# Loading the first expert tile's two register values at the end of the routing program, with three unread products there and the first three tiles outside the loop

**Trace summary.** One profiled execution on the slowest core, in us unless ns is written; L12 is line 12 of the kernel. 1 busy time (PEld: TensorE's weight loads), 2 busy tenths in 40 slices (PEclk: granted clock), 3 DMA queues, 4 the chain that ended last, 5 costly groups with the idle time before them and its releaser, 6 DMA issues. The chain is left out here.

```text
span 1113.4 us, 13362 instructions
## 1 busy us (share of the span) xinstructions
PE 1008.5 (91%) x3535; PEld 531.7 (48%) x3536; DVE 555.8 (50%) x1659; ACT 374.8 (34%) x1016; POOL 448.1 (40%) x567
## 2 busy tenths in 40 slices
PE   6788889999998969799938999999999999999995
PEld 6686555555544435335523444444444444444442
DVE  5645789899987788978982111111111111111111
ACT  2333777778765328748820000000000000000000
POOL 3843465456553010008715433443333333333331
PEclk9878999999999989999958999999999999999998
DMA  7320111110000331003758573464637355373332
GB/s 299 128 86 1 49 49 39 57 39 1 1 1 0 152 114 39 0 1 146 292 220 301 138 228 79 128 180 128 176 77 228 76 137 164 75 226 75 75 76 38
DMA packets 38463, 120.25 MB, mean 108 GB/s; under 512 B 6221, under 2 KB 9352, under 8 KB 38409
## 3 DMA queue, kind: packets, MB, share of 16 engines
q1 hardware_dynamic: 25592, 79.77, 19.6%
q0 software_dynamic: 12816, 39.86, 16.3%
HBM read 82.91 MB, written 36.70 MB: 107 GB/s over the span
## 5 line engine op out<-in xcount | busy, mean ns | idle before, releaser
L2091 PE MATMUL bank<-T,X 128*128 x1184 | 510.0, 594 | 4.4 <-issue 4.4
L2091 PEld LDWEIGHTS bank<-T,X 128*128 128x128 f32 x1184 | 225.5, 191 | 288.2 <-issue 288.2
L2136 DVE TENSOR_SCALAR X<-bank,col_p 128x512 f32<-128x512 f32 x37 | 27.8, 751 | 392.3 <-PE bank L2091 392.3
L2109 ACT ACTIVATE X<-bank,col_p 128x512 f32<-128x512 f32 x37 | 25.4, 687 | 494.4 <-PE bank L2091 494.4
L2045 POOL DMA_INDIRECT X<-x_nrm,col_s x152 | 145.8, 959 | 50.7 <-issue 46.2
L2054 POOL DMA_INDIRECT out_dram<-X,col_d x37 | 60.0, 1622 | 262.9 <-DVE X L2136 246.7
L479 POOL TENSOR_TENSOR rs<-ve,neg_half 128x4 f32<-128x4 f32 x36 | 37.5, 1041 | 116.9 <-DVE ve L960 116.9
L645 PE MATMUL bank<-nat,T 128*128 128x512 f32 x128 | 69.9, 676 | 10.5 <-issue 7.8
L826 ACT ACTIVATE M<-X,T 128x256 bf16<-128x256 f32 x152 | 74.9, 497 | 0.5 <-POOLq L475 0.5
L814 ACT ACTIVATE X<-bank,T 128x512 f32<-128x512 f32 x64 | 43.9, 687 | 58.3 <-PE bank L645 56.7
L1493 DVE STREAM_TRANSPOSE X<-X 128x1024 f32<-128x1024 f32 x39 | 48.4, 1240 | 30.0 <-DMA X<-x_nrm,col_s 27.1
(11 more groups left out here) (339 smaller groups left out, 1442.1 us busy)
## 6 DMA issues: line engine op xcount, KB each, us to landing
T<-in_L_ffn_expert_w_dram SPq DMA_DIRECT2D x8, 4096.0 KB, 17.7
out_dram<-X SPq DMA_DIRECT2D x17, 512.0 KB, 5.6
M<-in_x_dram SPq DMA_DIRECT2D x16, 512.0 KB, 7.2
X<-in_x_dram SPq DMA_DIRECT2D x16, 512.0 KB, 6.4
x_nrm<-H SPq DMA_DIRECT2D x16, 512.0 KB, 3.0
T<-in_ctx_dram SPq DMA_DIRECT2D x9, 512.0 KB, 3.8
X<-x_nrm,col_s POOLq DMA_INDIRECT x152, 3.8
X<-in_ctx_dram SPq DMA_DIRECT2D x4, 512.0 KB, 7.0
```

What stands on the lines that cost most here:

```text
L2091: mm = nc.tensor.matmul(bank[2 * u + n][:, :], xgt[u][:, k, :], Tf[:, ds(odd * D + (k * N + n * BANK), BANK)], start=(k == 0), stop=(k == ...
```

**Timings so far.**

| | us |
|---|---|
| median of 3 runs (1115.56 to 1115.64) | 1115.56 |
| the profiled execution, its own time | 1115.22 |
| its span in the trace | 1113.4 |
| TensorE busy with products | 1008.5 (91%) |
| of that, the experts' products (line 2091, 1184 instructions) | 510.0 |
| idle of TensorE ahead of those products | 4.4 |

**Reference program.**

```python
x = x + _L0_ffn_ref(_layernorm(x, axis=-1), gate_w, expert_w)

def _L0_ffn_ref(x, gate_w, expert_w):        # E = 8 experts, each 1024 x 1024, float32
    gate_logits = jnp.einsum('bsh,he->bse', x, gate_w)
    top_vals, top_idx = jax.lax.top_k(gate_logits, 2)
    probs = jax.nn.softmax(top_vals, axis=-1)
    onehot = jax.nn.one_hot(top_idx, E, dtype=x.dtype)
    w_e = jnp.einsum('bsk,bske->bse', probs, onehot)
    expert_out = jnp.einsum('bsh,eho->bseo', x, expert_w)
    return jnp.einsum('bseo,bse->bso', expert_out, w_e)
```

**Modification.** At the end of TensorE's stream in the routing block, behind the last sum's signal, the two numbers of tile 0 are loaded into registers, and three products follow that nobody reads. They go into bank 0. In the next block, tile 0 uses these registers instead of loading its own, and tiles 0, 1 and 2 are written out ahead of the loop, which begins with its second turn. The other engines' streams are as they were.

```diff
         r_sel = sem("r_sel")
+        tile0 = []
...
                 mm.then_inc(p_mm, 1)
+                tile0.append(pe.value_load(ready_i[0:1, 0:1], min_val=1, max_val=E))
+                tile0.append(pe.value_load(odd_i[0:1, 0:1], min_val=0, max_val=1))
+                keep_busy(0, 3)
...
-                def products(i, u):
+                def products(i, u, loaded=None):
                     j = i * IN_FLIGHT + u
-                    ready = pe.value_load(ready_i[0:1, ds(j, 1)], min_val=1, max_val=E)
-                    odd = pe.value_load(odd_i[0:1, ds(j, 1)], min_val=0, max_val=1)
+                    if loaded is None:
+                        ready = pe.value_load(ready_i[0:1, ds(j, 1)], min_val=1, max_val=E)
+                        odd = pe.value_load(odd_i[0:1, ds(j, 1)], min_val=0, max_val=1)
+                    else:
+                        ready, odd = loaded
                     pe.wait_ge(w_ready, ready)
...
                 pe.sem_inc(tile_mm, 1)
-                with pe.Fori(0, ITER) as i:
+                products(0, 0, tile0)
+                for u in range(1, IN_FLIGHT):
+                    products(0, u)
+                with pe.Fori(1, ITER) as i:
                     for u in range(IN_FLIGHT):
                         products(i, u)
```

**Predicted.** TensorE was taken to bound the expert stage. An earlier start (0.4 us), an earlier clock rise (1.0 to 1.65) and the loop's first turn (0.1 to 0.2) summed to 2.0 us: 1113.5 us, range 1112.6 to 1115.3.

**After the run.** Change in run time: -0.25%.

| | before | changed |
|---|---|---|
| median, us | 1115.42 | 1111.74 |
| lowest to highest of 11 runs | 1112.70 to 1115.64 | 1110.57 to 1113.82 |
| ratio, with 95% interval | | 0.9975 (0.9965 to 0.9984) |
| the profiled execution: its own time / span | 1115.22 / 1113.4 | 1113.80 / 1112.0 |

By the ratio the change is worth 0.25% (0.16 to 0.35), about 2.8 us. The profiled execution of the changed kernel is one of its slowest, 1.4 us under that of before, so this pair of profiles cannot explain the whole gain. Line 2098 is line 2091 of before.

What follows compares the result with a forecast made beforehand.

Steps and rivals of the forecast that it cites:

- TensorE bounds the stage: Expert stage: TensorE's products run 510.04 us without a gap, so gain is possible only ahead of the first tile or in the first products.
- The two register loads cost some 2.3 us at the crossing: Between the crossing and the first product: of 2.63 us of issue, about 2.3 us estimated for two loads and the loop's set-up.
- the loop's first turn: At the entry of the experts' loop: writing its first turn out ahead was to gain 0.1 to 0.2 us.
- The loads would end past VectorE's transpose: End of the routing program: loads moved to 585.8 end about 588.1, delay the crossing some 0.6 us; about 1.7 us hidden.
- The tile would start 0.8 us earlier: First tile: queued behind loads and 1.3 us of products, it starts near 589.4; worth 0.4 us at the half clock.
- a term that the forecast put at nothing: Between the unread products and the first tile: the tile was to start near 589.4, as the products end, with no delay.
- The clock would rise 2 to 3 us earlier: TensorE's clock in the first products: products from 588.1 on bring the rise forward, gaining 1.0 to 1.65 us.
- a rival in which it rises no earlier: TensorE's clock in the first products: with no earlier rise only 0.5 us is gained, 1115.0 us; no chance of its own given.
- a branch of that size, 2.8 us if the loads end before VectorE does: At the crossing: loads ending before VectorE's transpose, which ends at 587.22, give a gain of 2.8 us; no chance given.
- The chance of 0.42: Whole kernel: chance of being faster by over 0.2%, beside 0.54 for within 0.2% and 0.04 for slower.
- The strongest way to slower: At the crossing: loads and products outlast the 4.38 us gap, clock stays low, longer program starves issue; about 1116.0 us; slower 0.04.

**Why the prediction was right on the direction, and which of its terms were off.**

The main cause of the measured 0.25% has two parts. First, the two register loads no longer stand between the crossing of the programs and the tile: the issue time there fell from 2.63 to 0.51 us (0.17 of that is the loop's entry), and counted from the same point of the routing program the tile starts 1.6 to 2.1 us earlier. Second, in the executions where TensorE's clock had risen to its full level ahead of the last weighted sums (between 582.7 and 584.0 us, under the four unread products that the kernel before has there too), the three new ones keep it there up to the tile. The experts' chain then takes 508.41 and 508.52 us in two profiled executions of the change, against 510.04 before, and reaches its end 3.3 to 3.6 us sooner than before. In two others the clock had not risen, the chain took 510.17 and 510.36 us, and the end came only 1.2 to 1.4 us sooner. The mean of the four is 2.4 us, beside the 2.8 us (1.8 to 3.9) of the timed runs.

That the products hold the clock rests on six profiles in which it was at its full level under the last sums. In the three without the new products (the kernel before, the one with three tiles written out alone, and one of the two profiles with the loads moved and no products) it fell about 0.9 us after the last sum; in the three with them (two of the change, one with six products) it did not fall.

That both parts are needed is shown by taking them singly. With the loads moved but no products the kernel measured 0.9994 (0.9985 to 1.0003) of the time before; with the products but the loads left in place, 1.0004 (0.9995 to 1.0013). So the two together gain more than the sum of both, 0.7 us and nothing. The one profile with products ahead of loads that were left in place is of the kind in which the clock had not risen; that the loads' 2.64 us of issue there let a risen clock fall again is therefore argued and not seen. The loads' gain is partly given back without products: TensorE idled 2.40 us ahead of the tile in one execution in which the clock had risen, the clock fell, and 5.4 us of products ran at 1.2 GHz, 2.1 us more than in the profile before. The three tiles outside the loop, alone, measured 1.0002 (0.9993 to 1.0011).

**TensorE bounds the stage, so the gain can only come ahead of the first tile or in its first products: right.** In every profile the products' chain is 508.4 to 508.5 us plus half of the time at the low level.

**The two register loads cost some 2.3 us at the crossing: about right.** The issue time fell by 2.12 us with the loads moved and three tiles ahead of the loop, and by 0.17 us with those tiles alone, so the loads' part is 1.95 us. Two more loads ahead of the loop added 2.82 us. The 0.17 us is the size that was forecast for the loop's first turn.

**The loads would end past VectorE's transpose, holding the crossing back 0.6 us, so that only 1.7 us were hidden: wrong.** They were hidden whole. With the loads moved and no products, VectorE waited 0.42 us at the crossing, exactly as before. The estimate started the loads only when the last sums had ended. In the traces they run behind the sums' issue, not behind their end: at the low clock the unread products follow the 1.78 us of sums without a gap, and at the full clock they start 1.4 us after the first sum's start (1.42 in one profile), only 0.36 us after the last sum's end. The Trainium skill ("Perfetto Trace Analysis", Per-instruction lifecycle) says that the sequencer is free for the next instruction once it has pushed a matmul into the wait queue. The traces agree, with the 1.42 us just named.

**The tile would start 0.8 us earlier: too small by half.** It is 1.45 us in the profiled execution and 1.6 to 2.1 us counted from a common point. The loads' missing delay makes the difference: the products were forecast to start 2.3 us after the sums' end, and they started at most 0.36 us after it. Part of this was eaten by a term that the forecast put at nothing: it let the tile follow straight upon the products, but 0.82 us lay between them even at the low clock, 0.51 of it issue behind the crossing. The products hold the crossing 0.4 to 0.6 us (VectorE waits 0.84 and 0.98 us instead of 0.42), and that only at the low clock, where three take 1.49 us; at the full level three take 0.82 us and hold nothing.

**The clock would rise 2 to 3 us earlier, worth 1.0 to 1.65 us, with a rival in which it rises no earlier: wrong, and neither came.** In half of the profiled executions of the change the clock was low up to the tile and rose only 1.3 and 0.9 us earlier than before, counted from the common point. The earlier start and the earlier rise, each at half its length, give 1.4 and 1.2 us there, as measured; the low stretch after the start was no shorter, 3.6 and 4.0 us against 3.3. In the other half the low stretch vanished, worth 1.5 to 1.6 us beside the whole of the earlier start. The prediction looked for the effect of the products on the next rise; in the executions that gained most they prevented a fall. The profile before held the sign of it: its last sixteen sums took 1.05 us, against 1.78 in executions where the clock was low there, so its clock was at the full level there and fell in the pause behind them. The Trainium skill ("TensorE: Matmul & The Clock Gate", Part 1: The HAM clock gate) says that how many matmuls a kernel runs at the low level differs from run to run of the same kernel. The traces agree: 4.0, 3.6 and twice 0.0 us for the change.

**1113.5 us, a gain of 2.0 us or 0.18%, range 1112.6 to 1115.3:** the measured ratio, 0.9975, would make 1112.8 of the 1115.56 that the forecast started from; the median itself was 1111.74, below the range. The gain of 2.8 us is larger for the two reasons above: loads hidden whole, and a clock that in part of the executions is never low in this stage. The prediction had a branch of that size, 2.8 us if the loads end before VectorE does. Its condition held; but read as an addition to the sum of 2.0 us it still counts on a rise 2 to 3 us earlier in every execution, which no profile shows, so that its figure agrees is in part luck. The chance of 0.42 for a gain of over 0.2% stood for the clock's uncertainty, which proved real: it differs between executions. The strongest way to slower, loads and products outlasting the gap and a longer program starving TensorE, did not occur.

What stays open: why a load costs 1.41 us in the added pair and 0.98 (half of 1.95) in the moved one, and why two of them take at most 1.42 us behind the sums, is not settled. The DMA engines were busy for 0.85 of the issue time with the added pair, 0.68 of that of before, and 0.17 of the stretch around the last sums (584.0 to 586.5 us) in a profile of the change, but no run separated that. Why the clock has risen ahead of the last sums in some executions and not in others is open too. Four profiles of the change, two of each kind, also say little about how often each kind occurs. Some timed executions of the kernel before took only 1112.7 us, and none of these was profiled; the comparison from the common point rests on one profile of it, which the one with three tiles written out alone repeats within 0.1 us. The two profiles with the loads moved and no products end 1.7 and 1.0 us sooner than before, both more than the 0.7 us of that kernel's timed ratio, but within its interval. Six products instead of three measured 0.9982 (0.9973 to 0.9990), no more gain than three; its one profile is of the kind without a low stretch, and what it takes in the other was not seen.

**What to carry to other kernels.**

A value that an engine's first instruction of a new program needs is best loaded behind the last queued work of the old program, where the queue hides it: here 1.95 us left the path. Filler products gained nothing here while 2.6 us of issue parted them from the real work, so first remove what parts them from it, and then test both together; singly, neither of these two edits had a gain clear of noise. When a kernel's times spread over 3 us, take several profiles and pair each with its own time, since a single pair of profiles explained only half of this gain.

**What the runs showed of the hardware.**

Two loads of one number each into TensorE's registers, with nothing queued ahead of them, cost 1.95 us (the pair that was moved) and 2.82 us (the pair that was added). Behind sixteen queued products they and the issue of those products took 1.42 us at most. The clock fell to 1.2 GHz about 0.9 us after the last product in the kernel before (sums ended near 585.80, fall near 586.7), though it had been at the full level through 583.5 to 586.5:

```profile
583.50:586.50 3.00, 1.10 (x17) 1.00 0.17 55
586.75:593.25 6.50, 3.06 (x4) 0.50 0.75 281
```

In a profile of the change, with 2.07 us of products in the 4.68 us ahead of the tile, it did not fall at all, and in another it stayed up through 1.88 us of idle time right ahead of the tile.
